# A table of counts for unread TensorE products, and new order tables, in a kernel of two woven streams

## What was changed

`fill` goes. In its place `unread` issues products of 128 x 128 by 256 bf16 columns, whose output nobody reads, ahead of waits all over TensorE's program; how many stand at each place is a digit of a table, one table for batches 0 to 6 (7 products in each) and one for the last (269). The wait for `low` moves from the end of the substitution's slices to the first of them, several pairs of waits change places, and the `ORDER` tables of all five engines are replaced for the six stretches in which batches 1 to 6 of stream A are woven with batches 0 to 5 of stream B. The order of stream H, and of the last stretch (batch 7 of A with batch 6 of B and the local layers behind it), stays. The diff is cut to its core, and of the order tables the first changed lines of TensorE's are shown.

```diff
+        UNREAD = dict(xT="0", v="0100", stacked="0", ctxT="0", x1="00", T_copied="0", rowsT="000",
+            substitution="0100000", product="011", state="0002000000000000", y="00",
+            turn_q="00010000", turn_k="00000000", hT="00", turn_probs="0000000000000000",
+            context="0000000000000000", wo="00", y_new="00", normed="00", h_ready="00", glu="00",
+            scores="0000000000000000", hidden="00", w2="00")
+        UNREAD_LAST = dict(xT="0", v="0003", stacked="0", ctxT="1", x1="00", T_copied="0", rowsT="012",
+            substitution="2101202", product="060", state="0044513471030410", y="46",
+            turn_q="25073625", turn_k="29968665", hT="49", turn_probs="0630014020233280",
+            context="0010202000102000", wo="22", y_new="00", normed="79", h_ready="68", glu="10",
+            scores="0140130716300010", hidden="00", w2="30")
+
+        def unread(name, n, b, to, start=True):
+
+            for _ in range(int((UNREAD_LAST if b == B - 1 else UNREAD)[name][n])):
+                nc.tensor.matmul(to, pick16[:, 0:P], pick16[:, :], start=start, stop=True, skip_group_check=True)
...
         def delta_pe(pe, b):
             ofa, ofd = counted(A_COUNTS, b), counted(D_COUNTS, b)
             y = ys[b % 2]
-            yield
+            unread("x1", 0, b, bank(3, 0, 256))
+            yield
+            unread("x1", 1, b, bank(3, 0, 256))
...
             for n in range(SUB_SLICES + 1):
-                yield
-
+                if n == 0:
+                    pe.wait_ge(sd["low"], ofd("low", 8))
+                unread("substitution", n, b, bank(0, 0, 256))
+                yield
+
+            unread("substitution", SUB_SLICES + 1, b, bank(0, 0, 256))
             pe.wait_ge(sd["level"], ofd("level", 1))
             pe.wait_ge(sd["inv_in"], ofd("inv_in", 32))
-            pe.wait_ge(sd["low"], ofd("low", 8))
...
+            unread("product", 1, b, bank(2, 0, 256))
             pe.wait_ge(sd["flipped"], ofd("flipped", 3))
             pe.wait_ge(sd["added"], ofd("added", 1))
...
             for n in range(1, NCH):
+                if n > 1:
+                    unread("state", n, b, bank(2 + n % 2, 0, 256), start=False)
                 pe.wait_ge(sd["state"], ofd("state", n))
...
-            def fill(n):
-
+            def only_last(name, n=0):
                 if b == B - 1:
-                    for _ in range(n):
-                        nc.tensor.matmul(bank(0), pick16[:, 0:P], strip16[:, 0:P].unsqueeze(1).to_broadcast([P, NT, P]),
-                                         start=True, stop=True)
+                    unread(name, (UNITS2 if name == "scores" else 1) * l + n, b, bank(0, 0, 256))
 
             if l == 0:
+                if b:
+                    unread("y", 0, b, bank(7, 0, 256))
                 pe.wait_ge(s["o_sq"], once("o_sq", 1))
                 nc.tensor.matmul(bank(7), cst[:, C_BLK32:C_BLK32 + P], hs[:, :], start=True, stop=True
                                  ).then_inc(s["o_ms"], 1)
             else:
-                fill(4)
+                unread("y", 1, b, bank(7, 0, 256))
...
             def turn(t):
-                fill(6 if t == NT - 1 else 1)
-                pe.wait_ge(s["rotated_q"], past("rotated_q", t + 1))
                 if t == 0 and l == 0:
                     pe.wait_ge(s["s1"], once("s1", 1))
                 if t:
                     pe.wait_ge(s["turned_q"], past("turned_q", t))
+                unread("turn_q", NT * l + t, b, bank(7, 0, 256))
+                pe.wait_ge(s["rotated_q"], past("rotated_q", t + 1))
                 for c in range(4):
                     a = (t % 2) * QK + c * P
                     last = nc.tensor.transpose(bank(7, c * P, (c + 1) * P), rot[:, a:a + P], ident)
                 last.then_inc(s["turn_q"], 1)
                 yield
-                fill(6 if t == NT - 1 else 1)
-                pe.wait_ge(s["rotated"], past("rotated", t + 1))
                 pe.wait_ge(s["v_copied"], past("v_copied", min(t + 2, NT)))
                 if t:
                     pe.wait_ge(s["turned_k"], past("turned_k", t))
+                unread("turn_k", NT * l + t, b, bank(6, 0, 256))
+                pe.wait_ge(s["rotated"], past("rotated", t + 1))
...
             def turn_probs(u):
-                pe.wait_ge(s["probs"], past("probs", u + 1))
                 if u:
                     pe.wait_ge(s["probsT_copied"], past("probsT_copied", u))
+                unread("turn_probs", UNITS2 * l + u, b, bank(6, 0, 256))
+                pe.wait_ge(s["probs"], past("probs", u + 1))
...
+                if d == 0 and g:
+                    pe.wait_ge(s["ctxT"], past("ctxT", g))
+                if d == 0:
+                    unread("context", UNITS2 * l + u, b, bank(7, 0, 256))
                 pe.wait_ge(s["probsT_copied"], past("probsT_copied", u + 1))
...
             for m in range(UNITS2 + 3):
                 if m < UNITS2:
-                    fill(2)
+                    only_last("scores", m)
...
                 if 2 <= m < UNITS2 + 2:
-                    fill(1)
                     turn_probs(m - 2)
                 yield
+            unread("wo", l, b, bank(6, 0, 256))
...
+            unread("normed", l, b, bank(7, 0, 256))
             for t in range(NT):
-                fill(12 if t == 0 else 1)
...
-                fill(2)
+                if c == 0:
+                    only_last("w2")
+                if c == 2:
+                    unread("glu", l, b, bank(7, 0, 256))
...
         ORDER = {
             "tensor":
...
-                "H1 A20 H1 A9 H1 A2 H1 A12 H1 A31 B4 A2 B1 A2 B4 A1 B2 A1 B3 A1 B1 A1 B3 A1 B3 A2 B2 A1 B1 A1 B3 A1 B3 A1 "
-                "B2 A1 B3 A1 B4 A2 B2 A1 B2 A1 B1 A1 B3 A3 B2 A1 B3 A1 B2 A1 B1 A1 B1 A6 B1 A3 B1 A1 B2 A1 B2 A1 B2 A1 B3 "
-                "A2 B1 A1 B3 A2 B2 A1 B3 A1 B2 A1 B2 A3 B6 A3 B1 A5 B4 A1 B1 A1 B1 A1 B2 A3 B2 A2 B1 A2 B1 A1 B4 A3 B1 A1 "
-                "B3 A1 B2 A2 B1 A1 B3 A1 B3 A1 B4 A2 B4 A1 B1 A3 B1 A2 B1 A1 B2 A3 B2 A2 B1 A1 B1 A1 B1 A27 B4 A2 B1 A2 "
...
+                "H1 A20 H1 A9 H1 A2 H1 A12 H1 A31 B4 A3 B1 A1 B2 A1 B1 A1 B5 A1 B1 A1 B2 A1 B5 A2 B1 A1 B2 A1 B4 A1 B1 A1 "
+                "B3 A1 B3 A1 B1 A1 B3 A1 B2 A1 B2 A1 B1 A1 B2 A2 B1 A1 B2 A1 B2 A1 B3 A2 B2 A6 B1 A3 B1 A1 B1 A1 B2 A1 B3 "
+                "A1 B2 A1 B1 A1 B1 A1 B4 A2 B1 A1 B2 A2 B5 A2 B2 A1 B4 A4 B1 A4 B4 A1 B1 A4 B2 A1 B2 A1 B1 A3 B2 A1 B4 A3 "
+                "B1 A1 B3 A1 B1 A1 B1 A1 B1 A1 B1 A1 B3 A1 B1 A1 B2 A3 B8 A2 B1 A2 B1 A2 B1 A2 B4 A4 B1 A5 B1 A22 B4 A3 "
...
```

More of the change, by code:

```diff
@@ L502, in attention_pe @@
                 pe.wait_ge(sh["ready"], 1)
+            unread("xT", 0, b, bank(0, 0, 256))
             pe.wait_ge(sa["xT"], ofa("xT", 16))
             for t in range(NT):
+                unread("v", t, b, bank(0, 0, 256))
                 for half in range(2):
@@ L524, in attention_pe @@
                 if m == 0:
+                    unread("stacked", 0, b, bank(0, 0, 256))
                     pe.wait_ge(sa["stacked"], ofa("stacked", 64))
@@ L605, in attention_pe @@
                 yield
+            unread("ctxT", 0, b, bank(0, 0, 256))
             pe.wait_ge(sa["ctxT"], ofa("ctxT", G0))
@@ L627, in delta_pe @@
             yield
+            unread("T_copied", 0, b, bank(1, 0, 256))
             pe.wait_ge(sd["T_copied"], ofd("T_copied", 1))
@@ L655, in delta_pe @@
                 src = (qk_n[:, T:2 * T], scaled[:, 0:T], scaled[:, T:2 * T])[n]
+                unread("rowsT", n, b, bank(n, 0, 256))
                 if n == 0:
@@ L696, in delta_pe @@
             yield
+            unread("product", 0, b, bank(2, 0, 256))
             pe.wait_ge(sd["product_copied"], ofd("product_copied", 1))
@@ L719, in delta_pe @@
             yield
+            unread("product", 2, b, bank(2, 0, 256))
             pe.wait_ge(sd["uw_act"], ofd("uw_act", 1))
@@ L1320, in local_pe @@
                     if t == 0 and l == 0:
-                        fill(4)
+                        unread("hT", 0, b, bank(5, 0, 256))
                         pe.wait_ge(s["hT_rows"], once("hT_rows", 1))
@@ L1324, in local_pe @@
                     if t == 0 and l:
-                        fill(4)
+                        unread("hT", 1, b, bank(5, 0, 256))
                         pe.wait_ge(s["shift_high"], once("shift_high", 2))
@@ L1385, in context @@
                     pe.wait_ge(s["v_back"], past("v_back", 32))
-                if d == 0 and g:
-                    pe.wait_ge(s["ctxT"], past("ctxT", g))
                 for i in range(NT):
@@ L1420, in local_pe @@
             yield
+            unread("y_new", l, b, bank(6, 0, 256))
             pe.wait_ge(s["y_new"], past("y_new", 1))
@@ L1433, in local_pe @@
             yield
-            fill(3)
+            unread("h_ready", l, b, bank(4, 0, 256))
             pe.wait_ge(s["h_ready"], past("h_ready", 1))
@@ L1444, in local_pe @@
                         if half == 0:
+                            only_last("hidden")
```

## What the kernel has to compute

```python
# L0_attn: causal softmax attention over (8, 512, 128), 16 heads, D_K 8, D_V 64
scores = jnp.einsum('bhqd,bhkd->bhqk', q, k) / scale
...
attn = jax.nn.softmax(scores, axis=-1)
ctx = jnp.einsum('bhqk,bhkd->bhqd', attn, v)
...
# L0_ffn: mixture of 8 experts, the best 2 per token, capacity 512
# L1_attn: delta rule by chunks of 32, 4 heads of 32
for i in range(1, c):
    upd = jnp.einsum('bhnj,bhnjm->bhnm', attn[..., i, :], attn[..., :, :i])
    attn = attn.at[..., i, :i].add(upd)
attn = attn + jnp.eye(c, dtype=attn.dtype)
u = attn @ vc
w = attn @ kbc
def step(S, inp):
    q_i, k_i, u_i, w_i = inp
    a = jnp.where(incl_lower, jnp.einsum('bhik,bhjk->bhij', q_i, k_i), 0.0)
    u_new = u_i - w_i @ S
    o_i = q_i @ S + a @ u_new
    S = S + jnp.einsum('bhck,bhcv->bhkv', k_i, u_new)
    return (S, o_i)
...
# L1_ffn: DEPTH 2 layers of local attention (window 64, 8 heads of 64) and GLU
def _layer(x, wqkv, qs, ksc, wo, lg, lb, w1, b1, w2, b2):
    h = shift_token(x)
    q, k, v = jnp.split(h @ wqkv, 3, axis=-1)
    ...
    q = l2norm(q) * qs
    k = l2norm(k) * ksc
    q, k = rotary_xpos(q, k)
    o = local_attention(q, k, v)
    x = x + o @ wo
    h = layernorm(shift_token(x)) * lg + lb
    a, g = jnp.split(h @ w1 + b1, 2, axis=-1)
    return x + (a * gelu(g)) @ w2 + b2
```

## Where the time went without the edit

| | before |
| --- | --- |
| median of the runs, us | 2304.03 (2303.46 to 2306.09) |
| profiled execution's own time, us | 2308.75 |
| its span in the trace, us | 2306.9 |
| PE busy, us (share, matmuls) | 1791.1 (78%), 22372 |
| DVE, ACT, POOL busy, us | 1357.0, 1287.0, 540.5 |
| mean granted TensorE clock | 0.862 |
| chain that ended last | PE 35%, issue 31%, DVE 15%, POOL 9%, ACT 8%, DMA 1% |

### Profiler output for the unedited kernel

One profiled execution on the slowest core, in us unless ns is written; L12 is line 12 of the kernel. 1 busy time (PEld: TensorE's weight loads), 2 busy tenths in 40 slices (PEclk: granted clock), 3 DMA queues, 4 the chain that ended last, 5 costly groups with the idle time before them and its releaser, 6 DMA issues.

```text
span 2306.9 us, 53974 instructions
## 1 busy us (share of the span) xinstructions
PE 1791.1 (78%) x22372; PEld 1083.3 (47%) x22372; DVE 1357.0 (59%) x2969; ACT 1287.0 (56%) x3404; POOL 540.5 (23%) x597
## 2 busy tenths in 40 slices
PE   4688476987779776987789777977788777977777
PEld 3244234455445544454445535454445535445445
DVE  6733447474756657473847566574837566564654
ACT  1465338762676448762776348653866247652434
POOL 1322023130503032221503041312303050310330
PEclk6699678997899888997999878987899778997999
DMA  8424440012100200022100220032000310010000
GB/s 248 125 76 114 91 108 18 2 22 58 30 3 17 57 20 18 2 47 40 23 3 17 57 20 19 1 70 23 17 3 17 62 15 19 1 24 14 17 0 22
DMA packets 130208, 88.90 MB, mean 39 GB/s; under 512 B 75426, under 2 KB 120908, under 8 KB 126892
## 3 DMA queue, kind: packets, MB, share of 16 engines
q1 hardware_dynamic: 124332, 64.47, 11.7%
q10 hardware_dynamic: 2560, 14.68, 2.8%
q0 software_dynamic: 3072, 6.30, 2.2%
HBM read 41.77 MB, written 28.97 MB: 31 GB/s over the span
## 4 chain that ended last, share of the span: by engine, by line
PE 35%; issue 31%; DVE 15%; POOL 9%; ACT 8%; DMA 1%; SPq 0%; DVEq 0%; POOLq 0%; ACTq 0%
PE PS L1336 5%; PE PS L1448 4%; PE PS L600 4%; POOL area_b L1723 3%; DVE work_a L1013 2%; ACT work_a L823 2%; PE PS L508 2%; PE PS L1459 2%; POOL area_b L1732 2%; PE PS L769 2%; PE PS L572 2%; PE PS L610 2%; ACT work_a L843 1%; DVE area_b L1629 1%; PE PS L743 1%
## 5 line engine op out<-in xcount | busy, mean ns | idle before, releaser
L1723 POOL TENSOR_TENSOR area_b<-area_b,tables 128x256 f32<-128x256 f32 x256 | 212.5, 850 | 361.6 <-DVE area_b L1629 361.6
L823 ACT ACTIVATE work_a<-PS,work_a 128x512 bf16<-128x512 f32 (+3 forms) x512 | 265.6, 542 | 46.8 <-DVE work_a L962 46.6
L962 DVE TENSOR_REDUCE work_a<-PS 128x2 f32<-128x1024 f32 (+3 forms) x256 | 201.1, 819 | 93.4 <-PE PS L485 92.3
L843 ACT ACTIVATE work_a<-PS 128x1024 f32<-128x1024 f32 (+1 forms) x192 | 169.1, 881 | 101.5 <-PE PS L485 101.1
L1336 PE MATMUL PS<-wqkv,area_b 128*128 128x512 f32 x384 | 201.3, 652 | 10.3 <-DVE area_b L1629 9.7
L1535 ACT ACTIVATE area_b<-PS,neg_max 128x128 f32<-128x128 f32 x512 | 182.9, 386 | 26.0 <-DVE neg_max L1644 26.0
L600 PE MATMUL PS<-work_a 128*64 128x512 f32 (+3 forms) x1024 | 179.6, 453 | 0.0
L1739 POOL TENSOR_TENSOR rstd_b<-var_eps_b,minus_half 128x4 f32<-128x4 f32 x16 | 16.4, 1027 | 662.8 <-DVE var_eps_b L119 662.8
L1363 PE MATMUL PS<-area_b 64*64 64x128 f32 (+1 forms) x2048 | 146.6, 282 | 17.4 <-ACT area_b L1535 7.5
L538 PE MATMUL PS<-work_a 64*128 64x512 bf16 (+3 forms) x512 | 81.5, 361 | 90.2 <-ACT work_a L823 79.0
L1363 PEld LDWEIGHTS PS<-area_b 64*64 64x64 f32 x2048 | 116.1, 141 | 57.6 <-ACT area_b L1535 24.8
(11 more groups left out here) (309 smaller groups left out, 4051.4 us busy)
## 6 DMA issues: line engine op xcount, KB each, us to landing
work_a<-stack_d SPq DMA_DIRECT2D x32, 512.0 KB, 8.7
stack_d<-area_b SPq DMA_DIRECT2D x48, 192.0 KB, 3.1
v_back<-area_b ACTq DMA_DIRECT2D x16, 512.0 KB, 5.8
v_back<-area_b ACTq DMA_DIRECT2D x16, 384.0 KB, 3.7
stack_d<-area_b SPq DMA_DIRECT2D x32, 128.0 KB, 2.7
area_b<-in_L_attn_x_dram SPq DMA_DIRECT2D x4, 512.0 KB, 6.7
stack_d<-work_a SPq DMA_DIRECT2D x4, 512.0 KB, 7.2
work_a<-xnT_d SPq DMA_DIRECT2D x8, 256.0 KB, 3.0
```

Of the source, the lines that this page charges most:

```text
L823: nc.scalar.activation(dump0[:, n % 2 * T:n % 2 * T + (i + 1) * P], PS[:, a:a + (i + 1) * P], ACT.Exp, bias=neg_max0[:, k:k + 1], accum_ou ...
L843: nc.scalar.activation(probsT[:, a:a + 2 * n].rearrange("p (e c) -> p e c", e=2), PS[:, 0:1024].rearrange("p (e c) -> p e c", e=2)[:, :, 0 ...
L962: nc.vector.reduce_max(neg_max0[:, 2 * g * NT + i:(2 * g + 2) * NT:NT], at[:, :, Q_AT[i]:Q_AT[i] + (i + 1) * P], AX_X, negate=True).then_i ...
L1723: nc.gpsimd.tensor_tensor(to[:, n, :, r, :], src[:, n, :, 1 - r, :], table(2 * n + 1, t)[:, 32 * r:32 * r + 32].unsqueeze(1).to_broadcast( ...
```

## On the chip

The kernel needs nearly the same time, 0.3% more.

The changed kernel takes 2310.21 us (median of 20 runs, 2300.31 to 2324.98); the kernel before takes 2303.41 us over 20 runs beside them (2300.46 to 2310.36). The ratio is 1.003, with a 95% interval of 1.0017 to 1.0042: 0.3% slower. The runs also scatter over 25 us where those of before scatter over 10 us. The profiled execution took 2320.34 us (span 2318.5 us), so it is one of the slower ones.

A forecast was written before the change was run, and what follows sets the result against it. TensorE was taken to lead, at about 254.7 us per loop step. From 2304 us: minus 18 (3 us x 6 steps), minus 1 for the tail, plus 2 for the 49 products and the earlier `low` wait: 2287 us, range 2250 to 2317.

The forecast's parts named there:

- The new order was to gain 2 us per step: Loop steps weaving streams A and B: other local work fills TensorE's late gaps, 2 us per step over 6 steps.
- the 27 us at the end of the step that I had named: Three 9 us stretches late in each step: TensorE idle 10 us, and some 7 us more that full clock would save.
- The seven products of each ordinary batch: Short bf16 products in TensorE's program: too few to hold the clock up throughout, given 1 us per step.
- The last batch was to gain 1 us: Tail of local work: 269 products of 256 columns replace 144 of 512, 7% less in columns; 1 us gained.
- The strongest way to the other side: Delta chain: local products and early `low` wait delay its steps, 2 us lost per step, no clock gained, 2316 us; slower: 0.22.
- a step of the loop for a fixed length: Main loop, one batch's attention and delta stages woven with the previous batch's local layers: about 254.7 us per step.

## Looking back

### Why the prediction was wrong

The main cause of the measured 0.3% is the set of order tables. Put alone into the kernel before they took 2317.87 us, 1.0082 (1.0051 to 1.0112) of it; the changed kernel with the old tables back took 2304.44 us, 1.0012 (0.9996 to 1.0027) of it. The rest of the change does nothing that shows with the old tables and takes back part of the loss with the new ones.

- **The new order was to gain 2 us per step by letting other work into TensorE's gaps.** This is the step that failed: it priced the idle time that the order takes away and put at nothing what the order does to the clock and to the delta rule. The idle time came out as forecast, and for the most part where it was forecast: in one step of the loop it fell from 49.5 to 47.5 us, and 1.3 us of these 2 us lie in the 27 us at the end of the step that I had named. But TensorE's busy time rose from 205.7 to 210.1 us for the same work, since about 71 us of a step instead of about 64 us ran at 1.2 GHz. So the step grew by 2.4 us. With the new tables alone it grew by 2.9 us, to 258.1 us, also with less idle time (47.7 us).
- **Where the 2.4 us arise.** The clock fell most in two stretches: 60 to 95 us into a step from 0.85 to 0.79, where TensorE waits for ScalarE's exponentials near the end of one attention pass, and 205 to 230 us into it from 0.79 to 0.74 (means of five steps). The delta rule shows what reaches the end of a step: with the changed kernel its chain of states starts 245.9 us into the step instead of 243.5 us, and from there to the step's end it is 11.6 and 11.7 us. Of the 2.4 us, 0.3 us are there when the attention's output projection starts, and 1.9 us when ScalarE loads the table ahead of the delta rule's sigmoid. From VectorE's first convolution to that table load it took 10.3 us in every step before, 10.8 us after in the steps whose key projection ran at full clock, and 11.3 to 12.1 us in the others. So about 0.5 us per step is delay by order alone. Most of the rest goes with steps in which the projections, or the attention before them, ran longer at 1.2 GHz. No run held the clock fixed and changed the order, so this split is read from the traces and not proved.
- **The mean clock of whole runs says less than it seems.** It is 0.8631 over 12 runs of the kernel with the new tables and no early products and 0.8687 over 29 runs of the kernel before beside it, which points the same way. But the first 320 us of a run move it without moving the time: with the old tables in the changed kernel they were granted 0.76, with the new tables and no early products 0.85, and both took 320.9 us.
- **The seven products of each ordinary batch were to help the clock, for 1 us per step.** They do nothing that shows, and what moved the clock was the order: without them the changed kernel took 1.0032 (1.0007 to 1.0057), with them 1.003. A batch has room for more. With 23 more of them, ahead of the waits for the sums of squares and the normalised keys, the kernel took 2303.03 us (1.0007, 0.9985 to 1.0029) under the new order, and 2298.21 us, 0.998 (0.9963 to 0.9996), under the old. Both gains are likely and not proved: the intervals with and without the 23 products overlap under the new order and meet at 0.9996 under the old.
- **The last batch was to gain 1 us.** From its start to the end it took 444.9 us before and 442.7 us after, so 2 us. But the kernel before with only its tables changed, whose last batch is the old one, took 441.5 us there in its trace: so a difference of this size cannot be put down to the new products.
- **The strongest way to the other side** was said to be local products and the wait for `low` ahead of the delta chain, at 2316 us. The size was near, and the consequence came true: the chain of states starts 2.4 us later in the mean step. The cause is this one in part: some 0.5 us per step is local work that stands ahead of delta steps on VectorE and ScalarE, and the clock, which that rival took as merely not gained, was lost. The wait for `low` was not tried by itself; with the old tables it stands in the kernel of 1.0012 (0.9996 to 1.0027), so there it costs a few microseconds at most, unless something else in the change wins them back.

The prediction also took a step of the loop for a fixed length. The same instructions took 252.1 us in one step of the changed kernel and 262.2 us in another of the same execution, 253.7 to 257.2 us before. The Trainium skill (TensorE: Matmul & The Clock Gate, "What's actually happening") has the gate watch activity in windows that run freely, so that one kernel comes out differently by its phase. That fits these steps, and the 25 us over which the changed kernel's runs scatter, and no run here separates the phase from other causes; over its 20 runs span and mean clock go against each other with a correlation of -0.63. The same section of the Trainium skill puts the cost of the rise at a kernel's start at under 1% of a typical span. Here the clock falls again in every step, and a quarter of the span is at 1.2 GHz.

Three things stay open. How much of the loss is the clock and how much the order of VectorE's and ScalarE's work is read from traces alone. With the new tables, the moved waits and the new last batch bring the ratio from 1.0082 to 1.0032, and with the old tables they bring nothing; which of them does it was not tried. And which engine's table is at fault cannot be told: with TensorE's old table among four new ones the kernel took 2344.21 us (1.0187), with TensorE idle for 52.6 us of a step, so old and new tables do not fit each other.

### What to carry to other kernels

Judge an order of work by two sums over a stage, the idle time of the leading engine and its busy time at the granted clock, and then by when each step of the dependent chain starts, on every engine. Here an order with 2 us less idle time per step lost 2.4 us: more of the busy time fell at 1.2 GHz, and the delta rule's inputs came later. Take the clock of the stage itself, as the mean over a whole run can move with a stretch that costs nothing. Compare alike steps within one trace as well: when the same instructions take 252 us in one and 262 us in another, one profiled execution says little about 0.3%; with 12 to 20 runs the intervals here were 0.25 to 0.5% wide. Of unread products, 23 per step ahead of TensorE's waits came with about 0.3% less time with either order, a gain at the edge of the noise; seven spread over a step did nothing that shows.

### What the runs showed of the hardware that was not expected

The clock does not follow the sum of TensorE's idle time. In the 45 us from 160 us into the third step it was granted 0.90 both before and after, with two gaps of 3.81 us in all ahead of the delta rule's sums of squares and transposed rows and with three of 5.44 us. From 60 to 95 us into the third step it was 0.85 before and 0.76 after, with less idle time after (7.92 against 8.88 us of 35). No single wait over 2.5 us stood in either stretch. Nor does the time follow the clock everywhere: the first 320.9 us of two kernels took the same time at 0.76 and at 0.85. And the kernels with all the new tables are less steady: the standard deviation is 7.1 to 8.7 us in the four of them (6 to 20 runs each), and 2.6 to 4.6 us in the kernel before (20, 29 and 17 runs) and in the two others with the old tables. It does not go with the clock alone, as the kernel with TensorE's old table among new ones has the lowest mean clock, 0.853, and 4.8 us over its 5 runs.
